# Mamba scan on eight cores: four of the sixteen products with C made by GpSimd, and thought weight parts moved around the scan

### What is the reference?

```python
def L0_attn(x, W_in, conv_w, conv_b, W_x, W_dt, b_dt, A_log, D, W_out):   # x (4, 256, 256), d = 512, S = 16, R = 128
    xp, z = jnp.split(x @ W_in, 2, axis=-1)
    xc = silu(conv(xp) + conv_b)
    x_dbl = xc @ W_x
    dt_in, Bm, Cm = x_dbl[..., :R], x_dbl[..., R:R + S], x_dbl[..., R + S:]
    dt = softplus(dt_in @ W_dt + b_dt)
    A = -exp(A_log)
    def step(h, ins):                                  # over the 256 tokens
        u_t, dt_t, B_t, C_t = ins
        h = exp(dt_t[:, :, None] * A) * h + dt_t[:, :, None] * B_t[:, None, :] * u_t[:, :, None]
        return h, einsum('bds,bs->bd', h, C_t)
    y = scan(step) + xc * D
    return (y * silu(z)) @ W_out

def L0_ffn(x, ...):                                    # the thought stage
    thought = layer_norm(x)[:, -1, :] @ agg_w + agg_b
    for _ in range(4):
        t = gelu(layer_norm(thought) @ d1_w + d1_b)    # d1_w 256x1024
        thought = thought + (t @ d2_w + d2_b)          # d2_w 1024x256
    ...
x = layernorm(x + L0_attn(x, ...)); x = layernorm(x + L0_xattn(x, ...)); x = layernorm(x + L0_ffn(x, ...))
```

### Which lines change?

GpSimd makes the products with C of states 5, 8, 11 and 14, each issued behind the next state's drive. Their rows of C come from DRAM by one transfer into the space of the input weights. Seven of the weight parts are made before the first drive, one behind drive 2, the rest behind the scan: four and one before the root of the norm, three behind it. The two context parts move into the thought stage.

```diff
-        REST_FROM, THIRD_FROM, DOWN_FROM = 4, 8, 12
+        BY_POOL = range(5, MS, 3)
+        c_rows = w_in[:, 0, 0:len(BY_POOL) * TOK].rearrange("p (n t) -> p n t", t=TOK)
...
+        def reads_before(n):
+            return n - sum(m < n for m in BY_POOL)
+        def wait_read(eng, n, half=0):
+            if n in BY_POOL:
+                eng.wait_ge(read_by_pool, BY_POOL.index(n) + 1)
+            else:
+                eng.wait_ge(read_ready, reads_before(n) + 1 + half)
+        def read_out(eng, n):
+            eng.wait_ge(scan_done, n + 1)
+            if n in BY_POOL:
+                eng.wait_ge(c_loaded, 16)
+                c = c_rows[:, BY_POOL.index(n), :]
+            else:
+                eng.wait_ge(c_mm, reads_before(n) + 1)
+                c = psum[:, C + n % 2, 0:TOK]
+            if n >= 2:
+                eng.wait_ge(summed, n - 1)
+            for tiles in [slice(0, MC)] if n < MS - 1 else HALVES:
+                shape = [P, tiles.stop - tiles.start, TOK]
+                eng.tensor_tensor(read[:, n % 2, tiles, :], state[:, n % SLOTS, tiles, :], c.unsqueeze(1).broadcast_to(shape),
+                                  ALU.mult).then_inc(read_by_pool if n in BY_POOL else read_ready, 1)
...
@@ sync, behind the loads of w_out and x_tok
+            first = MS + BY_POOL[0]
+            sp.wait_ge(gate_mm, 2)
+            sp.dma_start(c_rows, bc_dram[first:2 * MS:3, :].partition_broadcast(P)).then_inc(c_loaded, 16)
...
@@ gpsimd
+            for q in range(PARTED):
+                take_first(q)
+            for q in range(PARTED - 1):
+                make_third(q)
             pool.wait_ge(dtu_ready, len(HALVES))
             for n in range(1, MS):
                 pool.wait_ge(b_loaded[n // PIECE], 16)
                 if n >= SLOTS:
                     pool.wait_ge(scan_done, n - SLOTS + 1)
                 drive_by(pool, n).then_inc(drive_ready, 1)
-                if REST_FROM <= n < REST_FROM + PARTED:
-                    take_first(n - REST_FROM)
-                elif THIRD_FROM <= n < THIRD_FROM + PARTED:
-                    make_third(n - THIRD_FROM)
-                elif DOWN_FROM <= n:
-                    take_first(PARTED + n - DOWN_FROM)
+                if n == 2:
+                    make_third(PARTED - 1)
+                if n - 1 in BY_POOL:
+                    read_out(pool, n - 1)
             for q in range(PARTED, 2 * PARTED):
+                take_first(q)
+            make_third(PARTED)
+            norm.gpsimd(pool)
+            for q in range(PARTED + 1, 2 * PARTED):
                 make_third(q)
-            hi, lo = sh.attention.ctx_parts
-            sh.experts.wait(pool)
-            pool.tensor_copy(hi[:, :, :], sh.ctx_own[:, :, :]).then_inc(ctx_hi_made, 1)
-            pool.wait_ge(ctx_hi_made, 1)
-            pool.tensor_tensor(lo[:, :, :], sh.ctx_own[:, :, :], hi[:, :, :], ALU.subtract).then_inc(ctx_lo_made, 1)
-            pool.wait_ge(third_made, 2 * PARTED)
-            pool.wait_ge(ctx_lo_made, 1)
-            norm.gpsimd(pool)
...
@@ tensor: no spreading of C for GpSimd's states, and the sums wait by wait_read
+                if n in BY_POOL:
+                    return
...
@@ vector
             for n in range(MS + 1):
                 if n < MS:
                     scan(n)
-                if n >= 1:
-                    read_out(n - 1)
+                if n >= 1 and n - 1 not in BY_POOL:
+                    read_out(v, n - 1)
...
@@ thought stage, gpsimd and tensor
             for i in range(K_STEPS):
                 add_beta(i)
+                if i == NT:
+                    pool.tensor_copy(hi[:, :, :], sh.ctx_own[:, :, :]).then_inc(ctx_hi_made, 1)
+                if i == NT + 1:
+                    pool.wait_ge(ctx_hi_made, 1)
+                    pool.tensor_tensor(lo[:, :, :], sh.ctx_own[:, :, :], hi[:, :, :], ALU.subtract).then_inc(ctx_lo_made, 1)
                 serve(pool, rs)
...
             a.wait(pe)
+            pe.wait_ge(sh.thirds_made, 8)
             gate_row(first)
```

More of the change, by code:

```diff
@@ L387, in stage_mamba @@
         rest_made, third_made = s("m_rest_made"), s("m_third_made")
-        sh.kv_hi_made, ctx_hi_made, ctx_lo_made = (s("m_" + n) for n in ("kv_hi_made", "ctx_hi_made", "ctx_lo_made"))
+        read_by_pool, c_loaded = s("m_read_by_pool"), s("m_c_loaded")
+        sh.thirds_made = third_made
+        sh.kv_hi_made = s("m_kv_hi_made")
         sums_made, minus_made, centred, y_summed, a_ready, ln_ready = (s("m_" + n) for n in (
@@ L406, in stage_mamba @@
         SUMS_FROM, MINUS_FROM, CENTRE_FROM = 4, 5, 6
-        REST_FROM, THIRD_FROM, DOWN_FROM = 4, 8, 12
+        BY_POOL = range(5, MS, 3)
+        assert BY_POOL[-1] == MS - 2
+        c_rows = w_in[:, 0, 0:len(BY_POOL) * TOK].rearrange("p (n t) -> p n t", t=TOK)
         DECAY, Y, BC, DT_IN, Z, C = 0, MC, MC, MC + 1, MC + 2, MC + 2
@@ L543, in _ @@
                     if n == MS - 1:
-                        pe.wait_ge(read_ready, n + 1 + h)
+                        wait_read(pe, n, h)
                     elif h == 0:
-                        pe.wait_ge(read_ready, n + 1)
+                        wait_read(pe, n)
                     mm = pe.matmul(psum[:, Y + h, :], sh.ident[:, :], read[:, n % 2, part, :].rearrange("p m n -> p (m n)"),
@@ L683, in scan @@
                 if n >= SLOTS:
-                    v.wait_ge(read_ready, n - SLOTS + 1)
+                    wait_read(v, n - SLOTS)
                 decay = psum[:, decay_bank(n):decay_bank(n) + 2, :].rearrange("p b n -> p (b n)")
@@ L687, in scan @@
                                      ALU.mult, ALU.add).then_inc(scan_done, 1)
[L689 to L698, removed]
             for n in range(MS + 1):
@@ L1153, in stage_thought @@
         gelu_done, gate_ready, beta_added, kv_lo_made = (s("f_" + n) for n in ("gelu_done", "gate_ready", "beta_added", "kv_lo_made"))
+        ctx_hi_made, ctx_lo_made = s("f_ctx_hi_made"), s("f_ctx_lo_made")
         w_kv, kv_hi, kv_lo = (w[:, :, :, :].rearrange("p c g n -> p (c g n)") for w in [sh.attention.kv] + sh.attention.kv_parts)
@@ L1173, in add_beta @@
                     pool.tensor_tensor(with_beta[:, t, :], x.tok[:, t, :], a.out_b[:, :], ALU.add).then_inc(beta_added, 1)
+            hi, lo = sh.attention.ctx_parts
             a.wait(pool)
@@ L1179, in _ @@
                 add_beta(i)
+                if i == NT:
[3 more added lines that the diff above has]
+                    pool.tensor_tensor(lo[:, :, :], sh.ctx_own[:, :, :], hi[:, :, :], ALU.subtract).then_inc(ctx_lo_made, 1)
                 serve(pool, rs)
             serve(pool, sh.rstd[:, :])
+            pool.wait_ge(ctx_lo_made, 1)
             norm.gpsimd(pool)
```

### What does the profiler show before the change?

The page is one execution under the profiler, slowest core; times in us unless marked ns, Lnnn a source line. Parts: engine busy times, 40 slices in busy tenths (PEclk is TensorE's granted clock), DMA queues, the critical chain, the costliest instruction groups (busy, mean ns, idle before and its releaser), DMA issues.

```text
span 406.5 us, 6654 instructions; the slowest of 8 cores (401.8 to 406.5 us)
## 1 busy us (share of the span) xinstructions
PE 349.7 (86%) x2298; PEld 271.2 (67%) x2298; DVE 260.5 (64%) x616; ACT 236.9 (58%) x544; POOL 185.6 (46%) x171
## 2 busy tenths in 40 slices
PE   6939777899999197688988989799999789999994
PEld 5623223388798066477867978689797578978673
DVE  1589999867544539676786797764357884523312
ACT  2796776404202087638579678787636679982221
POOL 0069999626510175834965694874214431000000
PEclk9987999999955579889998999999989999999998
DMA  5499700009920066541574634544009850000000
GB/s 149 162 238 294 210 0 0 0 7 234 306 104 2 0 181 137 103 77 55 129 135 133 147 74 112 97 146 96 2 0 268 246 128 2 1 2 2 0 0 14
DMA packets 32246, 40.56 MB, mean 100 GB/s; under 512 B 20316, under 2 KB 22268, under 8 KB 31101
## 3 DMA queue, kind: packets, MB, share of 16 engines
q1 hardware_dynamic: 32213, 40.15, 38.3%
HBM read 37.83 MB, written 0.21 MB: 94 GB/s over the span
## 4 chain that ended last, share of the span: by engine, by line
PE 23%; DVE 12%; issue 11%; ACT 5%; POOL 1%; POOLq 0%; DVEq 0%; ACTq 0%
PE psum L1693 4%; PE psum L168 3%; PE psum L2186 3%; PE psum L170 2%; PE psum L169 2%; PE psum L1681 2%; DVE s_acc L1950 2%; DVE s_seg L1986 2%; PE psum L2176 1%; PE psum L2193 1%; DVE s_seg L1985 1%; DVE s_bc L1950 1%; PE psum L226 1%; DVE a_neg_max L2372 1%; PE psum L1611 1%
## 5 line engine op out<-in xcount | busy, mean ns | idle before, releaser
L1950 DVE SCALAR_TENSOR_TENSOR s_acc<-psum,s_conv,s_acc 128x255 f32<-128x255 f32 (+2 forms) x96 | 38.8, 472 | 12.4 <-ACT s_acc L1763 12.4
L417 POOL TENSOR_TENSOR m_drive<-m_dtu,m_b_all 128x1024 f32<-128x1024 f32 x15 | 36.1, 2416 | 22.3 <-DVE m_dtu L673 22.3
L162 POOL TENSOR_TENSOR rstd<-rstd,root_power 128x2 f32<-128x2 f32 (+1 forms) x7 | 4.5, 638 | 88.1 <-DVE rstd L149 88.1
L547 PE MATMUL psum<-m_read,ident 128*128 128x512 f32 x64 | 33.3, 647 | 12.5 <-DVE m_read L697 12.5
L686 DVE TENSOR_TENSOR_SCAN m_state<-psum,m_drive 128x1024 f32<-128x1024 f32 x16 | 36.5, 2281 | 0.1
L613 ACT ACTIVATE psum<-m_dt,m_a 128x255 f32<-128x255 f32 x64 | 26.6, 462 | 13.0 <-DVE m_state L686 12.9
L1693 PE MATMUL psum<-s_ring_out,s_yg 128*128 128x256 f32 x128 | 32.0, 395 | 0.3 <-DVE s_yg L1996 0.3
L547 PEld LDWEIGHTS psum<-m_read,ident 128*128 128x128 f32 x64 | 11.4, 197 | 27.0 <-DVE m_read L697 18.3
L1693 PEld LDWEIGHTS psum<-s_ring_out,s_yg 128*128 128x128 f32 x128 | 24.5, 199 | 3.8 <-issue 0.7
L1900 POOL TENSOR_TENSOR s_sq_sum<-s_sq_sum,s_sq 128x512 f32<-128x512 f32 x15 | 21.6, 1440 | 7.6 <-ACT s_sq L1817 7.5
L1611 PE MATMUL psum<-x_feat,s_ring_in 128*128 128x256 f32 x96 | 24.7, 403 | 0.0
(11 more groups left out here) (390 smaller groups left out, 1067.4 us busy)
## 6 DMA issues: line engine op xcount, KB each, us to landing
s_ring_in<-in_s_w_in SPq DMA_DIRECT2D x32, 256.0 KB, 5.4
x_w_gu<-in_x_w_gu SPq DMA_DIRECT2D x1, 4224.0 KB
s_ring_out<-in_s_w_out SPq DMA_DIRECT2D x16, 256.0 KB, 5.0
x_w_dn<-in_x_w_dn SPq DMA_DIRECT2D x1, 2112.0 KB
f_d_w<-in_f_d_w SPq DMA_DIRECT2D x2, 1024.0 KB, 11.7
m_b_all<-m_bc_dram SPq DMA_DIRECT2D x4, 512.0 KB, 8.5
s_w_bc<-in_s_w_bc SPq DMA_DIRECT2D x1, 2048.0 KB, 12.7
a_w_q<-in_a_w_q SPq DMA_DIRECT2D x1, 2048.0 KB, 18.5
```

The costliest lines, as they stand in the source:

```text
L417: return eng.tensor_tensor(drive[:, n % SLOTS, :, :], dtu[:, :, :], b_all[:, n, :].unsqueeze(1).broadcast_to([P, MC, TOK]), ALU.mult)
L547: mm = pe.matmul(psum[:, Y + h, :], sh.ident[:, :], read[:, n % 2, part, :].rearrange("p m n -> p (m n)"), start=False, stop=n == MS - 1, ...
L1950: ins = v.scalar_tensor_tensor(out=dst[:, f, back:SEQ], in0=bank(b)[:, f, 0:SEQ - back], scalar=k.conv[:, row, SK - 1 - back:SK - back], i ...
```

### How long did it take before?

| | |
|---|---|
| three runs, median (lowest to highest) | 411.17 us (408.6 to 428.97) |
| the profiled execution's own time | 408.16 us |
| its span (slowest core) | 406.5 us |
| cores, shortest and longest span | 401.8 and 406.5 us |
| busy over the span: PE, DVE, ACT, POOL | 86%, 64%, 58%, 46% |
| 34 to 78 us (44 us): PE, DVE, ACT, POOL busy | 35.84, 44.00, 30.98, 43.62 us |
| scans (L686) x16 | 36.5 us, 2281 ns each |
| products with C (L697) x17 | 19.1 us |
| drives on GpSimd (L417) x15 | 36.1 us, 2416 ns each |

### What was predicted before the run?

VectorE sets the scan's pace at 3.31 us per state, with GpSimd as full. Product 14 earlier by 3.3 us, less 1.2 longer and 1 lost in rounds, gains about 1 us: 409.8 us expected, between 406 and 412.5.

### Did it help?

Slower: a run takes 2.3% more time than it did.

| | before | after |
|---|---|---|
| median (lowest to highest), 6 runs each | 410.88 us (408.6 to 428.97) | 423.96 us (419.24 to 444.62) |
| ratio of undisturbed executions, with 95% interval | | 1.0228 (1.0189 to 1.0268) |
| span of the slowest core, profiled execution | 406.5 us | 418.6 us |
| spans of the eight cores | 401.8 to 406.5 us | 410.3 to 418.6 us |

The kernel became 2.3% slower, about 9 us.

What follows compares the result with a forecast made beforehand.

Steps and rivals of the forecast that it cites:

- VectorE stands still for 1.35 us, three states cost 10.2 us and 0.1 for handovers: In the scan: VectorE waits 1.35 us for drive 7; three states cost 10.2 us instead of 9.93, plus 0.1 for handovers.
- the two terms that I had counted: In each scan round: GpSimd's product, 2.35 us, then its next drive, 2.31 us, making that drive ready after 4.66 us.
- Product 14 comes earlier at the end, 1 us gained net: At the scan's end: product 14 comes 3.3 us earlier, is 1.2 us longer and carries 1 us lost; about 1 gained.
- GpSimd is free of the seven parts at 23.1 us, before the first drive: Ahead of the scan: weights land at 16.0 us, seven parts take 7 us, GpSimd is free before the drive at 24.07.
- the parts behind the scan fall into its idle time: Behind the scan: the weight parts there, like the context parts, were to fall into GpSimd's idle time; no size given.
- The strongest way to a slower end: Ahead of the scan: first weights land at 21.2 us, the first drive starts 4 us late, the kernel takes 414 us.

### Why was the prediction wrong?

The forecast was 409.8 us, a gain of 1 us, within 406 to 412.5 us. The kernel became 2.3% slower; its undisturbed executions took 419.2 to 420.4 us.

**The main cause.** GpSimd makes its product with C between the drive of the next state and that of the one after, so VectorE stands still before every third scan. In that time TensorE has nothing to sum, falls to 1.2 GHz (granted clock 1.00 before, 0.68 in the stretch behind 3.00 us of idle time), and sums the next two products in 5.42 us where the full clock takes 3.70. GpSimd's next product needs the buffer of one of them and waits, the next drive comes later still, and VectorE stands still for up to 3.2 us. A round of three states took 12.1 us on the slowest core and 11.5 in the mean, where it took 9.94. With each product moved behind the drive after next, and nothing else changed, the scan fell from 53.4 to 45.8 us (before: 48.7); the product's place is the root. With ten filler matmuls in TensorE's idle time it fell to 51.0 us, with a third product buffer to 50.4: some 3 us of the scan's loss is the wait for a sum at the lower clock. About a third of that is not of the change's own making. TensorE begins the scan at the lower clock in both kernels (its first four passes take 3.5 to 3.8 us and not 1.98), and on five of the eight cores it is still behind when GpSimd wants the buffer for its first product; the first round takes 11.5 us in the mean and not 10.4. The kernel before had the slack to hide that.

**The second cause**, worth 3.7 us of the 9, is that GpSimd's weight parts slowed VectorE ahead of the scan and behind it.

**"VectorE stands still for 1.35 us, three states cost 10.2 us and 0.1 for handovers."** The mechanism was right, but one wait was missing. I counted GpSimd's product (2.35 us) and drive (2.31 us) and let the product start right behind its scan. It also waits for the sum of the product two states back. At the full clock that sum is just in time: it starts when the product is made, takes 2.0 us, and the scan meanwhile takes 2.2. At the lower clock it takes 3.7 us. The forecast put this wait at nothing and did not ask what clock TensorE would have once it stood idle. With the wait taken away by a third buffer the round was 10.44 us and the standstill 1.52 us, so the two terms that I had counted were right within 0.2 us.

**"Product 14 comes earlier at the end, 1 us gained net."** That was 2.1 us gained there, less 1 us lost in the rounds. The gain is real but smaller: without parts and with the product one drive later, 14.4 us lie between the last scan and the experts, where the kernel before needs 15.6. Of these 1.2 us, 0.8 stand before the gates; the other 0.45 come from GpSimd's root for the norm, which starts 0.08 us behind VectorE's last instruction and not 0.52. The forecast let product 14 decide when TensorE's last sums start. In that kernel it was ready at 71.48 us (core 2), but TensorE was busy with product 13 and the row of C for state 15 until 72.73, so the last sums start only 0.8 us earlier against the last scan. In the kernel as changed the gain was buried under the losses of the next point and of the lower clock: with a third buffer, with which the last sums run at the full clock, that stretch is 17.0 us, as changed 18.8. On the slowest core the two losses meet there: the longer mask comparisons hold the gates back, TensorE stands idle for 2.27 us, and the output projection runs at a granted clock of 0.68.

**"GpSimd is free of the seven parts at 23.1 us, before the first drive" and "the parts behind the scan fall into its idle time."** The timing was nearly right (free at 24.6 us on the slowest core, first drive at 25.85), but the conclusion failed: I looked at GpSimd's time only, and VectorE pays. Beside the parts, its two sums for dt took 2.63 us and not 1.29, its three mask comparisons 3.21 and not 0.69, the normalisation 2.17 and not 0.73. Without parts all three had their old lengths. From the sum for dt to the first scan the kernel without parts takes 3.8 us, with them 4.9 in the mean and up to 6.0, and behind the scan they cost 2.6 us (17.0 against 14.4). Together some 3.7 us. That is the least: on four cores the parts also met the four instructions of VectorE that make a diagonal matrix ahead of the sum for dt, which took 3.2 to 3.9 us and not 0.86. The Trainium skill has this rule in "SBUF — State Buffer", section "Who interferes with whom": VectorE instructions in a two-port mode contend with GpSimd, and so do those with two inputs in SBUF when GpSimd's instruction reads SBUF; those with at most one SBUF input outside those modes do not. The trace agrees for both numbers of inputs: the sums for dt, with two inputs in SBUF, were slowed, while the scans (2.28 us) and the two halves of the last product with C (1.29 us together), each with one input in PSUM, kept their lengths beside GpSimd. The comparisons and the normalisation take one tensor from SBUF and were slowed all the same; in which mode they run, no row shows.

**The account up to the thought stage.** The wait for sums at the lower clock 3.0 us in the scan and 1.8 behind it, product and drive in a row 1.7, parts 3.7, less 1.2 for the earlier product and the earlier root: 9.0 us, where the thought stage began 9.2 us later. These are differences of means between kernels, and the 1.8 us also hold what the lower clock and the parts cost only together.

**The strongest way to a slower end** was to be the first weights landing late. They landed in time; GpSimd began the parts at 16.70 us on the slowest core. The way that mattered was not among those I had priced.

**Open.** Behind the start of the thought stage the kernels differ by 0 to 3 us in the mean (297.4 us before, 298.9 after, 300.3 on the four undisturbed cores with the products back on VectorE). The cores of one kernel differ by more than that: before, five took 295.9 to 296.6 us and three 299.0 to 300.3; after, they took 296.1 to 301.1. The granted clock shows single stretches below 1.00 there, which differ from core to core. What sets them off was not tried, so 1.5 us of the change's loss stay unexplained, and so do the some 3 us that the later product and the version without parts give back there.

### What carries over to other kernels?

An instruction moved to another engine lands in an ordered queue: write down what stands behind it there and who waits for that. Where one engine takes over every third piece of work, put the piece behind the inputs of the next two steps, not between them. Before work is moved into an engine's idle time, look at what the engine that shares its access to SBUF does in that stretch. And give a wait for TensorE both prices, with the sums at either clock, when the change is going to make it idle.

### What the hardware did that I had not expected

- TensorE fell to the lower clock after idle times of only 3.00 us on one core and 1.98 us on another. The eight passes behind them took 5.42 and 5.64 us in place of 3.70. In the kernel before, with 0.70 us idle in each 3.31, the clock stayed at 1.00, and so it did with the product one drive later, with idle times of 0.35 and 1.33 us in each round. The Trainium skill tells of the same pattern in "TensorE: Matmul & The Clock Gate", section "HAM oscillation — how this bites in real kernels": a kernel whose compute comes in short pieces between waits starts each piece at the low clock. The trace agrees: behind the three idle times of the slowest core (3.00, 3.20 and 2.71 us) eight passes took 5.42, 6.28 and 5.33 us. Here the slow piece itself makes the next wait longer.
- An instruction of VectorE that contends takes at least about as long as the GpSimd instruction beside it, however short it is alone: beside parts of 1.03 us the mask comparisons took 1.12 us each, where three took 0.69 before, and so did the halves of the normalisation, where two took 0.73. The two sums for dt took 1.18 and 1.52 us, where two took 1.29 before. GpSimd's parts hardly suffered: four took 4.12 us, where in the kernel before four of the other kind in a row beside the scans took 4.02.
